# A decoder layer's cross-attention steps: feed-forward rows transposed by 64-row tiles, the second output product in another place

### What does this kernel compute?

```python
x = x + attn(layernorm(x))           # causal, window 64, 8 heads of 64, rotary positions
x = x + xattn(layernorm(x), ctx)     # causal, 16 heads of 64; keys and values from ctx
x = x + ffn(layernorm(x))            # below

h = einsum('btd,hd->bth', x, ternary(W_fc))    # 256 -> 1024
h = layernorm(gelu(h)) * ln_w + ln_b
return einsum('bth,dh->btd', h, ternary(W_proj))
```

### Which lines change?

The feed-forward rows are no longer transposed in 128x128 blocks between the groups, but by 64-row tiles at the end of the second and the fourth `b_group` of a step (`c_tr_64`), where they follow the attention transposes; the copies out of PSUM (`c_hi_64`, `h_lo_64`) take halves of 64 columns. In `b_group` the wait for the transposes moves to the last attention product of the block. The second output product of the step before, `b_out(i - 1, 1)`, moves from between the two value products to behind the second group and its scores, and the residual after cross-attention is added for each sequence by itself (`b_resid`). The other engines' orders are changed to suit. The last group's code keeps the 128x128 transposes.

```diff
-            def av(ph, i, w, v):
-                for b, head, buf, h, col in ph.products(w):
+            def av(ph, i, w, v, next_waits=None):
+                products = ph.products(w)
+                for k, (b, head, buf, h, col) in enumerate(products):
+                    if next_waits is not None and k == len(products) - 1:
+                        next_waits()
...
+            def c_tr_waits(m, b, freed, count):
+                pe.wait_ge(C.gn_ready, NB * m + b + 1)
+                pe.wait_ge(freed, count)
+
+            def c_tr_64(m, b):
+
+                for j in range(FC):
+                    for r in range(2):
+                        rows = slice(HD * r, HD * r + HD)
+                        last = nc.tensor.transpose(ps_p[r][:, j * HD:(j + 1) * HD], g[b][rows, j * P:(j + 1) * P],
+                                                   ident[rows, rows])
+                last.then_inc(C.gt_ready, 2)
...
-            def b_group(i, w):
+            def b_group(i, w, mo=None, freed=None, count=None):
...
+                def transposes_wait():
+                    tr_waits(X, i, w)
+                    if mo is not None:
+                        c_tr_waits(mo, w // 2, freed, count)
...
-                tr_waits(X, i, w)
-                if not first:
-                    av(X, pi, pw, vB)
+                    av(X, pi, pw, vB, transposes_wait)
                 tr(X, i, w)
+                if mo is not None:
+                    c_tr_64(mo, w // 2)
...
 # TensorE, b_step
                 b_v(i, 1, 0)
+                b_v(i, 1, 1)
                 if start:
                     pe.wait_ge(A.resid_done, G)
-                    ln_transposes(X, n)
                 else:
-                    b_out(i - 1, 1)
-                b_v(i, 1, 1)
-                if n is not None and not start:
-                    pe.wait_ge(X.resid_done, i)
-                    ln_transposes(X, n)
+                    pe.wait_ge(X.resid_done, NB * i - 1)
+                ln_transposes(X, n)
...
-                b_group(i, 1)
+                if mo is None:
+                    b_group(i, 1)
+                else:
+                    b_group(i, 1, mo, X.v_ready, 4 * i + 4)
...
                 b_s(i, 3)
...
-                    if mo is not None:
-                        c_tr_half(mo, 0, 0, X.ka_ready, n + 1)
...
+                if not start:
+                    pe.wait_ge(X.xl_ready, n + 1)
+                    b_out(i - 1, 1)
+                for c in range(2):
+                    b_q(n, c, (C.hl_ready, 4 * mo + 1) if mo is not None else None)
+                for c in range(2):
+                    b_k(n, c)
                 if m is not None:
...
+                    pe.wait_ge(X.resid_done, NB * i)
                     ln_transposes(C, m)
-                if mo is not None and n is not None:
-                    c_tr_half(mo, 0, 1, X.kd_ready, 3 * n + 1)
                 b_group(i, 2)
...
+                if mo is None:
+                    b_group(i, 3)
+                else:
+                    b_group(i, 3, mo, X.kd_ready, 3 * n + 3)
+                b_s(n, 1)
                 if mo is not None:
                     pe.wait_ge(C.xl_ready, m + 1)
                     c_out(mo, 0, ps_x)
-                    if n is not None:
-                        c_tr(mo, 1, (X.kd_ready, 3 * n + 2), (X.kd_ready, 3 * n + 3))
...
-                b_group(i, 3)
-                if n is not None:
-                    b_s(n, 1)
...
 # ScalarE
+            def c_hi_64(m, b):
+                if not (isinstance(m, int) and m == 0):
+                    act.wait_ge(C.out_ready, NB * (m - 1) + b + 1)
+                act.wait_ge(C.gt_ready, 2 * (NB * m + b) + 2)
+                for r in range(2):
+                    copy(hTh[:, b, :, r * HD:(r + 1) * HD], ps_p[r][:, :].rearrange("p (j n) -> p j n", j=FC)
+                         ).then_inc(C.hh_ready, 1)
...
                 pt_copy(X, i, 0)
+                exp(X, i, 4)
                 b_v(i, 1, 0)
-                exp(X, i, 3)
-                exp(X, i, 4)
                 b_v(i, 1, 1)
                 if n is not None:
                     x_hi(X, n)
                     ctx_hi(n)
+                if mo is not None:
+                    c_hi_64(mo, 0)
                 exp(X, i, 5)
...
                 if mo is not None:
-                    c_hi(mo, 1)
+                    c_hi_64(mo, 1)
                 o_hi(X, i, 2)
                 pt_copy(X, i, 3)
+                if n is not None:
+                    exp(X, n, 2)
                 table_for(ACT.Gelu)
                 c_gelu(m, 0)
                 c_gelu(m, 1)
                 table_for(ACT.Exp)
                 if n is not None:
+                    exp(X, n, 3)
                     b_v(n, 0, 0)
-                    exp(X, n, 2)
                     b_v(n, 0, 1)
...
 # VectorE
+            def h_lo_64(m, b):
+                for r in range(2):
+                    dve.wait_ge(C.hh_ready, 2 * (NB * m + b) + r + 1)
+                    half = slice(r * HD, (r + 1) * HD)
+                    tt(hTl[:, b, :, half], ps_p[r][:, :].rearrange("p (j n) -> p j n", j=FC), f32(hTh[:, b, :, half]),
+                       ALU.subtract).then_inc(C.hl_ready, 1)
+
+            def b_resid(i, b):
+                dve.wait_ge(X.out_ready, NB * i + b + 1)
+                row = x_row(NB * i + b)
+                tt(row, ps_x[:, b * D:(b + 1) * D], row, ALU.add).then_inc(X.resid_done, 1)
...
                 if not start:
                     recip(X, i, 3)
-                    resid(X, i - 1, ps_x)
                 recip(X, i, 4)
...
+                if mo is not None:
+                    h_lo_64(mo, 0)
+                mask_max(X, i, 6)
+                mask_max(X, i, 7)
+                recip(X, i, 5)
+                if not start:
+                    b_resid(i - 1, 1)
+                    dve.wait_ge(X.resid_done, NB * (m + 1))
+                    nc.vector.memset(scratch[:, :], 0.0)
+                    x_stats(C, m)
+                o_lo(X, i, 0)
+                recip(X, i, 6)
                 if not start:
                     x_norm(C, m)
...
 # GpSimd, b_step
                 if m is not None:
                     p_norm(X, i, 3)
-                    x_rstd(C, m)
-                    pool.wait_ge(C.xn_ready, m + 1)
                 p_norm(X, i, 4)
                 if n is not None:
                     ctx_lo(n)
                 p_norm(X, i, 5)
                 if mo is not None:
                     g_weight(mo, 1)
+                if m is not None:
+                    x_rstd(C, m)
+                    pool.wait_ge(C.xn_ready, m + 1)
+                if mo is not None:
                     add_bias_row(mo)
```

More of the change, by code:

```diff
@@ L709, in bias_row @@
                 last.then_inc(cb_summed, 1)
-            def b_group(i, w):
+            def b_group(i, w, mo=None, freed=None, count=None):
                 pi, pw = (i, w - 1) if w else (i - 1, 3)
                 first = isinstance(i, int) and i == 0 and w == 0
-                if not first:
+                def transposes_wait():
+                    tr_waits(X, i, w)
+                    if mo is not None:
+                        c_tr_waits(mo, w // 2, freed, count)
+                if first:
+                    transposes_wait()
+                else:
                     av_waits(X, pi, pw)
-                tr_waits(X, i, w)
-                if not first:
-                    av(X, pi, pw, vB)
+                    av(X, pi, pw, vB, transposes_wait)
                 tr(X, i, w)
+                if mo is not None:
+                    c_tr_64(mo, w // 2)
             def b_step(i, n, m, mo):
@@ L744, in b_step @@
                 b_s(i, 3)
-                if n is not None:
-                    for c in range(2):
-                        b_q(n, c)
-                if n is not None:
-                    for c in range(2):
-                        b_k(n, c)
-                    if mo is not None:
-                        c_tr_half(mo, 0, 0, X.ka_ready, n + 1)
-                elif mo is not None:
-                    c_tr(mo, 0, (X.v_ready, 4 * i + 3), (X.v_ready, 4 * i + 4))
+                if not start:
[5 more added lines that the diff above has]
+                    b_k(n, c)
                 if m is not None:
[L756 to L759, removed]
+                    pe.wait_ge(X.resid_done, NB * i)
                     ln_transposes(C, m)
-                if mo is not None and n is not None:
-                    c_tr_half(mo, 0, 1, X.kd_ready, 3 * n + 1)
                 b_group(i, 2)
[L764 to L770, removed]
+                b_s(n, 0)
+                for c in range(2, 4):
+                    b_q(n, c)
+                for c in range(2, 4):
+                    b_k(n, c)
+                if mo is None:
+                    b_group(i, 3)
+                else:
+                    b_group(i, 3, mo, X.kd_ready, 3 * n + 3)
+                b_s(n, 1)
                 if mo is not None:
```

(47 more changed lines are left out.)

### What does the profiler show before the change?

How to read it: one execution, slowest core, us unless ns; L and a number is a source line. 1 busy time by engine, 2 the same in 40 slices (tenths; PEclk the granted TensorE clock), 3 DMA queues, 4 the chain that set the end, 5 groups by cost and what they waited for, 6 DMA issues and landing times.

```text
span 529.1 us, 14891 instructions
## 1 busy us (share of the span) xinstructions
PE 507.9 (96%) x5238; PEld 456.0 (86%) x5238; DVE 342.7 (65%) x1496; ACT 362.0 (68%) x1146; POOL 251.4 (48%) x248
## 2 busy tenths in 40 slices
PE   8778899999999999999999999999999999999897
PEld 8667789888989889888999899889989989988797
DVE  4686687788773546379766566656546655565686
ACT  4166676667577788787696677688679668668832
POOL 3675675686674243142382345136137235423650
PEclk9899999999999999999999999999999999999999
DMA  8401101101110050000000000000002000000001
GB/s 285 158 2 42 42 2 43 40 2 38 41 61 3 1 180 2 1 22 1 2 21 2 1 17 8 2 0 20 0 0 79 0 20 1 1 20 1 1 2 59
DMA packets 11168, 16.16 MB, mean 31 GB/s; under 512 B 752, under 2 KB 9200, under 8 KB 11120
## 3 DMA queue, kind: packets, MB, share of 16 engines
q1 hardware_dynamic: 11120, 15.54, 8.7%
HBM read 13.44 MB, written 2.10 MB: 29 GB/s over the span
## 4 chain that ended last, share of the span: by engine, by line
PE 81%; DVE 9%; ACT 3%; issue 3%; POOL 3%; DMA 1%; SPq 0%; DVEq 0%; POOLq 0%
PE ps_p L400 14%; PE ps_p L402 12%; PE ps_p L401 12%; PE ps_o L424 8%; PE ps_t L435 5%; PE ps_s L534 5%; PE ps_x L400 3%; PE ps_x L401 3%; PE ps_x L402 3%; PE ps_p L553 2%; PE ps_p L476 2%; PE ps_p L554 2%; PE ps_p L565 2%; PE ps_x L577 2%; PE ps_x L576 2%
## 5 line engine op out<-in xcount | busy, mean ns | idle before, releaser
L873 ACT ACTIVATE prob<-prob,mx 128x128 f32<-128x128 f32 x384 | 148.8, 391 | 32.5 <-DVE mx L1193 32.5
L1576 POOL TENSOR_TENSOR prob<-prob,rc 128x512 f32<-128x512 f32 x96 | 99.8, 1046 | 121.1 <-DVE rc L1200 114.4
L873 ACT ACTIVATION_READ_ACCUMULATOR prob<-prob,mx 128x1 f32 x384 | 72.9, 190 | 0.0
L1193 DVE CUSTOM_DVE_ANT_0 prob<-ps_s,mask_c 128x128 f32<-128x128 f32 x256 | 56.9, 287 | 6.3 <-issue 6.2
L861 ACT ACTIVATE probT<-ps_t 128x512 f32<-128x512 f32 x96 | 51.7, 592 | 13.0 <-PE ps_t L435 12.6
L1200 DVE RECIPROCAL rc<-sm 128x4 f32<-128x4 f32 x96 | 16.5, 174 | 60.0 <-ACT prob L873 60.0
L1583 POOL TENSOR_TENSOR ropec<-ropec,ropes 128x256 f32<-128x256 f32 x64 | 47.3, 761 | 2.8 <-DVE ropes L1221 2.8
L1204 DVE TENSOR_TENSOR ol<-ps_o,oh 128x512 fp32r<-128x512 f32 x48 | 33.0, 687 | 19.3 <-ACT oh L861 19.3
L1645 POOL TENSOR_TENSOR grstd<-gvareps,neghalf 128x1 f32<-128x1 f32 x16 | 8.8, 551 | 69.4 <-DVE gvareps L1383 69.4
L400 PE MATMUL ps_p<-xh,w1h 128*128 128x256 f32 x128 | 37.5, 293 | 1.9 <-DVE ropes L1221 1.7
L861 ACT ACTIVATE vB<-ps_p 128x512 f32<-128x512 f32 x32 | 19.0, 593 | 29.8 <-PE ps_p L402 29.8
(11 more groups left out here) (195 smaller groups left out, 1688.1 us busy)
## 6 DMA issues: line engine op xcount, KB each, us to landing
stage<-wx SPq DMA_DIRECT2D x8, 512.0 KB, 3.4
craw<-ctxT SPq DMA_DIRECT2D x8, 256.0 KB, 2.9
out<-x_sb SPq DMA_DIRECT2D x7, 256.0 KB, 2.1
x_sb<-x SPq DMA_DIRECT2D x1, 1536.0 KB, 10.2
w1raw<-wqkv SPq DMA_DIRECT2D x2, 512.0 KB, 6.1
fraw<-wfcT SPq DMA_DIRECT2D x1, 1024.0 KB, 5.0
fraw<-wprojT SPq DMA_DIRECT2D x1, 1024.0 KB, 8.2
x_sb<-x SPq DMA_DIRECT2D x2, 256.0 KB, 4.3
```

The costliest lines, as they stand in the source:

```text
L873: last = nc.scalar.activation(p, p, ACT.Exp, bias=mx[:, t % 4, h:h + 1], scale=-1.0, accum_out=sm[:, t % 4, h:h + 1])
L1193: last = nc.vector.tensor_tensor_reduce(prob[:, t % 4, h * P:(h + 1) * P], bank[:, h * P:(h + 1) * P], masks[:, h, :], -1.0, 3.0e38, ALU.a ...
L1576: tt(p, p, bcast(rc[:, t % 4, :], P), ALU.mult).then_inc(ph.normed, 1)
```

### What were the times without the change?

| what | us |
|---|---|
| median of three runs | 529.87 |
| the profiled execution's own time | 530.89 |
| its span in the trace | 529.1 |
| TensorE busy in the span | 507.9 (96%) |
| ScalarE busy | 362.0 (68%) |
| VectorE busy | 342.7 (65%) |
| GpSimd busy | 251.4 (48%) |
| TensorE's share of the chain that ended last | 81% |

### What was predicted before the run?

The prediction took TensorE to bound the cross steps: 529.9 us, less 3.5 for cheaper transposes in five steps, plus 1.0 for new waits, gives 527.4 us, range 525.4 to 530.4.

### Faster or slower?

Run time stayed within half a per cent, down by 0.24%.

| | before | after |
|---|---|---|
| median, us (16 runs each) | 529.89 | 528.79 |
| lowest to highest, us | 528.49 to 531.46 | 527.76 to 529.37 |
| profiled execution, its own time / its span, us | 530.89 / 529.1 | 527.76 / 526.0 |

The ratio of after to before is 0.9976, with a 95% interval of 0.9966 to 0.9987: faster by 0.24% by that ratio; the two medians lie 1.1 us apart. The first lines of the page of the kernel after: busy us of each engine, share of the span and instructions.

The account below looks back on a forecast made before the run.

Parts of the forecast that it names:

- TensorE is the bound, so only its own row of instructions and its waits count.: Steady cross steps: TensorE busy all 50.00 us of a 50 us stretch, other engines 18 to 37 us.
- The transposes fall from 1.98 to 1.28 us a step.: Feed-forward transposes, steps 2 to 6: thirty-two 64-row transposes, 0.64 us per sixteen, replace sixteen whole blocks, gaining 0.70 us a step.
- New waits of 0.2 us a step, from the chain over GpSimd's root and from the first gelu.: Cross steps: later residual, GpSimd's root behind other work, and gelu behind a moved exponential cost 1 us in all.
- So steps 2 to 6 gain 3.5 - 1.0 = 2.5 us.: Five steps with feed-forward transposes: 3.5 us gained by cheaper transposes, less 1.0 us allowed for new waits.
- The moved work is the same, and the gain is that of five steps.: Second output, attention and score products only change places, their work unchanged; only steps 2 to 6 gain, 3.5 us.
- the late wait saves nothing where TensorE does not wait: Attention products: moving the wait for transposes late inside them was given no gain, as TensorE does not wait there now.
- The likeliest case: Whole kernel: 527.4 us from 529.9; chance of faster by over 0.2% was 0.68.
- The slower case: GpSimd's root chain 1 us late in six steps costs 6 us, giving 532.4 us; slower by over 0.2%: chance 0.17.

### Why was the prediction right, and where it was not?

The main cause of the outcome: the five steps with feed-forward transposes became 2.35 us shorter, because 64-row tiles behind other 64-row tiles cost 0.50 us for one sequence where whole blocks cost 0.88 (in eight) to 1.10 (in two fours, a short wait included); and 1.78 us of that were given back in steps 0 and 1, most of it in one wait of 1.47 us. With the last group's 0.59 us less, the time fell by 1.1 us, to 528.79.

- *TensorE is the bound, so only its own row of instructions and its waits count.* Right. It is busy 50.00 of 50 us in a steady stretch before and after.
- *The transposes fall from 1.98 to 1.28 us a step.* Right in kind, mis-sized. They fell to 2 x 0.50 = 1.00 us. The prediction took 0.64 us for sixteen tiles from the attention transposes, which follow products over all 128 rows; the feed-forward tiles follow tiles of their own kind. With one sequence's tiles put between whole-row products, in the old order, the run took 0.65 us. So about 0.15 us of the 0.64 was the way into the form, which the second run does not pay. With whole blocks put behind the attention transposes instead, they took 1.02 us, the score products behind them 1.09 us instead of 0.95, and the kernel 534.33 us. The Trainium skill, page "TensorEngine Tiling (Array Packing)", section Key Properties, says that changing the tiling mode drains TensorE and that different tiles can run in parallel. The 0.50, 0.65 and 1.02 us agree with it.
- *New waits of 0.2 us a step, from the chain over GpSimd's root and from the first gelu.* The allowance was too small, and the chain over GpSimd had no part in it. GpSimd's chain had the normalised rows ready 0.73 us ahead of TensorE. The waits seen are 0.20 us at the fourth group, whose last attention product now also waits for what the transposes behind it need (of these VectorE's copy of the keys is the latest: it starts at 371.22 us and takes 0.69), and 0.16 us at the second sequence's first feed-forward product, which waits for a gelu that stands behind an exponential; the prediction had named this second one as close. In one step the balance is -1.98 + 1.00 + 0.20 + 0.16 = -0.62 us, and that step fell from 43.99 to 43.35. It does not close for all: the five steps became 0.20 to 0.64 us shorter, 0.47 on the mean, as the steps of the kernel before differ among themselves (43.75 to 44.00 us). Why they do stays open, and so does another wait of 0.20 us at the second group of step 3.
- *So steps 2 to 6 gain 3.5 - 1.0 = 2.5 us.* Measured 2.35. That they come so close is in part luck: the new transposes were priced 0.28 us a step too dear and the waits 0.16 too cheap, which by itself would have made 3.1 us; the shorter steps of the kernel before bring it to 2.35.
- *The moved work is the same, and the gain is that of five steps.* This is the step that failed. It counted the five steps with the new transposes and left out steps 0 and 1, whose orders the change also rewrites. There the bias row's product waited 1.47 us for a bank, because ScalarE did a moved exponential (four heads, 1.5 us) ahead of the copy that frees it; shorter waits came in at the product that sums up the weights' sizes (0.59 us), at score products (0.32 us) and at one group of attention products (1.26 us instead of 1.02), and some 0.9 us of older waits went. With that exponential put back behind the copies in step 1 alone, the kernel took 527.18 us, which is within 0.3 us of the 527.4 forecast.
- *The end.* The prediction had no term for the last step, whose own code keeps the whole blocks. The stretch became 0.59 us shorter. In the kernel before, two groups of attention products there waited 2.2 us for probabilities from GpSimd, which only the transposes behind them need; in the kernel after, they waited 1.1 us, 0.8 for ScalarE's copy of the transposed probabilities and 0.3 for VectorE's copy of an earlier attention result. Two parts of the change reach this step: the wait for the transposes stands at the last attention product, and one exponential fewer is left for ScalarE. No run separated them. The prediction's argument that the late wait saves nothing where TensorE does not wait holds for the steady steps; in this one TensorE did wait.

The likeliest case was thus 1.4 us too low, inside its range, and the gain came out at less than half of its size mainly for a reason that the prediction did not look for. The slower case that it named, GpSimd's chain late by 1 us in each step, did not occur.

### What carries over to other kernels?

When the price of a short instruction run is read from a trace, look at what stands ahead of it: part of the duration can belong to the change of form, and a second run of the same form does not pay it. When an order is rewritten in a step function that also serves the first steps and the last, go through each variant for itself: a move that is free in the loop can stand in front of a one-time product. And where spans differ by a few microseconds, cut both traces at the same instructions before explaining the difference.

### What did the runs show of the hardware?

Going from products over 128 rows to fp32 transposes by 64-row tiles cost about 0.15 us (a run of sixteen took 0.65 us, and 0.50 behind tiles), going from tiles to whole 128x128 transposes as much (1.02 against 0.88 us for eight), and so did going from these to score products over 64 rows (1.09 us, and 0.95 behind tiles). Per 128x128 block, whole transposes took 0.11 us in a run (0.88 / 8), and those by tiles 0.06 us (0.50 / 8).
